# Product-key memory with attention on one core: the sixteenth row of three heads copied row by row by SP and ACT in place of a gather

## The chip, the cores and the metric

The kernel runs on one core of a Trainium2 chip. The metric is the device time of one execution in microseconds; with one core it is that core's time.

## What is computed

`x` is (16, 512, 128), float32, and stays within the kernel as 64 tiles of 128 tokens. First comes a graph layer (`x + gnn(layernorm(x))`, two small products with batch norms), then `x + ffn(layernorm(x))`, where nearly all the time goes. Cut to what matters, for each token and each of 8 heads:

```
kv_scores, indices = _pk(x, Wq_pk, pk_keys)                 # the 16 best of 128 x 128 pairs of keys, softmax
ind = indices + offsets[None, None, :, None]                # head h looks into rows h * 16384 and on
k = jnp.einsum('bnhk,bnhkd->bnhd', kv_scores, keys_table[ind])
v = jnp.einsum('bnhk,bnhkd->bnhd', kv_scores, values_table[ind])
sim = jnp.einsum('bihd,bjhd->bhij', q, k)                   # then causal attention over 512 tokens
out = jnp.einsum('bhij,bjhd->bhid', attn, v)                # then a product with Wo
```

So each token and head needs 16 rows out of a table in HBM. The kernel keeps the keys' and the values' row side by side, so that one row of `table` has 256 floats, 1,024 bytes.

## The kernel before, in words

Unit s is head `h` of tile `t`, s = 8t + h; there are 512 units. A loop over 16 batch elements has 33 iterations c: 32 units and one in which the last unit is finished. Each engine has its own program with its own order, and semaphores tie them.

**POOL** (lines 268 to 280) issues 16 gathers for a unit, one for each k of the 16. A gather takes 128 indices from column k of `row_index[:, h, :]`, one a partition, and brings 128 rows of 1,024 bytes into `rows[:, h % 4, k, :]`. Ahead of a unit POOL waits for `index_ready` (the unit's indices) and `combined` (the unit four before is done with the buffer; `combined` starts at 4). The 16 gathers signal in three groups, `GROUPS`: k 0 to 7 for DVE, 8 to 13 and 14 to 15 for PE.

**DVE**, in iteration c (lines 823 to 866): masks the scores of unit c - 1 and takes their maximum (846, 849), sums rows 0 to 7 with their weights (`combine_part`, 769 to 777), scales the probabilities of unit c - 1 (839, 841), then prepares the indices and weights of unit c + 4: `pick_halves`, `pick_sums` up to `neg_best` (722), and `pack_and_sort` (737 to 764) after ACT's exponential. Line 756 makes `row_index`.

**PE**, in iteration c (538 to 593), in this order: scores of unit c - 1 (545); rows 8 to 13 of unit c, each as a product of a diagonal matrix of weights with the rows (535); the transposes of the probabilities of c - 1 (559); rows 14 and 15 (535, after the wait for the last group at 563); DVE's part through the identity (566), which increments `combined`; the attention of c - 1 (570); the key scores of unit c + 5 (515); the transpose of the new keys and the query product (584, 585); the output product of c - 1 (591).

**ACT**, in iteration c (397 to 438): two of the eight diagonals of unit c + 1 (368), the exponential of the scores of c - 1 (409), three diagonals, a piece of the next tile's front in iterations 0 to 2 of a tile (346, 351, 355), the copy of the transposed probabilities (421), the exponential of unit c + 4 (364), three diagonals, then keys and values out of PSUM once the unit is combined (`k_now` 427, `v_store` 428), the attention (432), the key scores (359), and the turned keys and query (436, 437). A wait that needs a register's value has a small register operation ahead of it (an `ALU_OP`, as at line 358), and line 404's is an instruction of its own, an `EVENT_SEMAPHORE`.

**SP** (lines 238 to 251) loads `x_in` two tiles ahead (244), stores a tile's result (248) and waits for the store's landing (251). `result` and `x_in` have two buffers each.

Of the kernel before, what the change touches and what calls it, by code (L numbers as in the profile page):

```python
# [20 lines left out]
P = 128  # L21
BATCH, SEQ = 16, 512
# [14 lines left out]
NUM_KV = NUM_KEYS * NUM_KEYS  # L37
PAD_TILES = 3
GROUPS = [(0, DVE_ROWS), (DVE_ROWS, TOPK - 2), (TOPK - 2, TOPK)]
LOWEST = -3.4028234e38  # L40
# [13 lines left out]
ROW_BIAS = 128  # L54
LOW_BITS = 15


# [20 lines left out]
def build(nc, x, adj, vecs, w1t, w2t, wqpk_t, keys_t, wq, table, wo, out):  # L78
# [6 lines left out]
    with ExitStack() as ctx:  # L85
# [71 lines left out]
        got_row, got_high = sb("got_row", [P, TOPK], i32), sb("got_high", [P, TOPK], i32)  # L157
        row_index = sb("row_index", [P, HEADS, TOPK], u32)
        weight = sb("weight", [P, HEADS, TOPK])
        weight_sum = sb("weight_sum", [P, 1])  # L160
# [41 lines left out]
        part_ready = sem("part_ready")  # L202
        rows_in = [[sem(f"rows_in{g}_{h}") for h in range(HEADS)] for g in range(len(GROUPS))]
        combined, kv_ready, kq_mm, kq_ready = sem("combined"), sem("kv_ready"), sem("kq_mm"), sem("kq_ready")
        sim_ready, max_ready, probs_exp, probs_ready = (
# [6 lines left out]
        dve_own = sem("dve_own")  # L212
        dve_gate, pool_gate = sem("dve_gate"), sem("pool_gate")

# [3 lines left out]
        @block.sync  # L218
        def _(sp):
            sp.dma_start(adj_sb, adj.rearrange("(m p) n -> p m n", p=P)).then_inc(adj_in, 16)  # L220
            sp.dma_start(vec_sb[:, :], vecs).then_inc(small_in, 16)
            sp.dma_start(w1_sb[:, :], w1t).then_inc(small_in, 16)
            sp.dma_start(w2_sb[:, :, :], w2t).then_inc(small_in, 16)
            with sp.Fori(0, BATCH // 2) as b2_:
                for j in range(2):
                    n = b2_ * 2 + j

                    sp.wait_ge(x_norm_made, n + 1)
                    sp.dma_start(x_batch[:, j, :].rearrange("p (m d) -> p m d", m=TILES),
                                 x_tiles[bass.ds(n * TILES, TILES)].rearrange("m p d -> p m d")  # L230
                                 ).then_inc(x_batch_in[j], 16)
# [6 lines left out]
            with sp.Fori(0, BATCH) as b:  # L238
                for ti in range(TILES):
                    t = b * TILES + ti  # L240

                    sp.wait_ge(x1_stats, t + 2)
                    j = (ti + 1) % 2
                    sp.dma_start(x_in[:, j, :], x_tiles[bass.ds(t + 3, 1)].rearrange("a p d -> p (a d)")
                                 ).then_inc(x_in_ready[j], 16)

                    sp.wait_ge(result_ready, t + 2)
                    sp.dma_start(out_tiles[bass.ds(t, 1)].rearrange("a p d -> p (a d)"), result[:, ti % 2, :]
                                 ).then_inc(out_stored, 16)
                    sp.wait_ge(out_stored, t * 16 + 16)  # L250
                    sp.sem_inc(result_stored, 1)
            for j in range(2):
                sp.wait_ge(x_in_ready[j], 16 * len(range(j, BATCH * TILES + PAD_TILES, 2)))
# [3 lines left out]
        def _(pool):  # L257
# [10 lines left out]
            with pool.Fori(0, BATCH * TILES) as t:  # L268
                for h in range(HEADS):
# [5 lines left out]
                    for g, (first, last) in enumerate(GROUPS):  # L275
                        for k in range(first, last):
                            pool.indirect_dma_start(  # L277
# [6 lines left out]
        def _(act):  # L284
# [81 lines left out]
            def make_diags(h, j, first, last):  # L366
# [3 lines left out]
                if last == PE_ROWS:  # L370
                    one.then_inc(diags_ready, 1)

            make_fold()
            evacuate_fold()
# [22 lines left out]
            with act.Fori(0, BATCH) as b:  # L397
                for c in range(UNITS + 1):
# [12 lines left out]
                    if c < UNITS:  # L411
# [5 lines left out]
                        if h == 2:  # L417
                            front_x2_t(b * TILES + ti + 1, (ti + 1) % 2)
                    if c > 0:
                        act.wait_ge(probs_turned, s)  # L420
                        act.activation(probs_t[:, 0:keys], ps_probs_t[:, 0:keys], ACT.Copy).then_inc(probs_t_ready, 1)  # L421
                    if c < UNITS:
                        candidate_exp(s + PREP_AHEAD)
                        make_diags(hn, jn, 5, PE_ROWS)

                        act.wait_ge(combined, s + RING + 1)
# [6 lines left out]
                    if c < UNITS:  # L433
# [3 lines left out]
                        act.activation(q_t[:, j, :], ps_turn[:, P:2 * P], ACT.Copy,  # L437
                                       scale=float(P) ** -0.5).then_inc(kq_ready, 1)


        @block.tensor
        def _(pe):
# [71 lines left out]
            def score(u, h, j):  # L514
                mm(ps_scores[:, 0:2 * NUM_KEYS], x2_t[:, j, :],  # L515
                   fold[:, h, :, :].rearrange("p s k -> p (s k)"), start=True, stop=True).then_inc(scores_mm, 1)

            make_fold()
            pe.wait_ge(memsets_made, 3)
# [7 lines left out]
            for u in range(SCORES_AHEAD):  # L527
                if u > 0:
                    pe.wait_ge(scores_ready, u)
                score(u, u, 0)  # L530
            pe.wait_ge(attn_w_in, 32)

# [5 lines left out]
            with pe.Fori(0, BATCH) as b:  # L538
                for c in range(UNITS + 1):
# [3 lines left out]
                    if c > 0:  # L543
                        pe.wait_ge(kq_ready, s)
                        mm(ps_sim[:, 0:(tp + 1) * P], q_t[:, jp, :], k_store[:, hp, 0:(tp + 1) * P],  # L545
                           start=True, stop=True).then_inc(sim_ready, 1)
                    if c < UNITS:
                        pe.wait_ge(diags_ready, s + 1)
# [13 lines left out]
                    if c < UNITS:  # L562
                        pe.wait_ge(rows_in[2][h], (b * TILES + ti + 1) * (16 * (GROUPS[2][1] - GROUPS[2][0])))
                        combine(c, PE_ROWS - 2, PE_ROWS)
                        pe.wait_ge(part_ready, s + 1)
# [31 lines left out]
        def _(dve):  # L597
# [134 lines left out]
            def pack_and_sort(u, h):  # L732
# [15 lines left out]
                for p in range(2):  # L748
# [7 lines left out]
                v.tensor_scalar(row_index[:, h, :], got_row[:, :], float(h * NUM_KV - ROW_BIAS), None,  # L756
                                ALU.add).then_inc(index_ready, 1)
                own.add(v.scalar_tensor_tensor(out=weight[:, h, :].bitcast(i32), in0=got[:, 1, :].bitcast(i32),
                                               scalar=(1 << LOW_BITS) - 1, in1=got_high[:, :],
# [56 lines left out]
            for u in range(PREP_AHEAD):  # L816
                pick_halves(u, u % 2)
                pick_sums(u)
                pack_and_sort(u, u)
            dve.wait_ge(mask_made, 2)  # L820
            own.restart()

            with dve.Fori(0, BATCH) as b:
                for c in range(UNITS + 1):
# [19 lines left out]
                    if c > 0:  # L844
# [62 lines left out]
```

## Time and profile before

| | us |
|---|---|
| median of 3 runs | 10,473.16 (10,472.41 to 10,474.22) |
| profiled execution, its own time | 10,455.13 |
| its span | 10,453.3 |
| mean granted TensorE clock of the span | 0.696 of full speed |

The median is 18 us, 0.17%, above the profiled execution. Times in the rows are microseconds from the span's start, or nanoseconds where they say so. PEld is TensorE's weight load, beside PE. Engine names with a q (SPq, ACTq, POOLq) are the engine's sequencer: register operations, waits and the issue of DMAs, which are not counted as busy. "idle before, releaser" is the time in which the engine stood idle ahead of the group and what ended most of it; "issue" means that nothing in the profile held it.

### The profile page before, as it was taken

To read this page: it belongs to the slowest core of one execution; us is meant where nothing else is said; L and a number is where in the kernel's file an instruction comes from. 1 tells how busy PE (TensorE), PEld (TensorE's weight loads), DVE (VectorE), ACT (ScalarE), POOL (GpSimd) and SP (SyncE) were. 2 spreads that over 40 slices of the span, in tenths; PEclk is the share of its full clock that TensorE was granted. 3 is DMA by queue.
4 is the path that set the end of the run, shared out by engine and by line. 5 is a ranking of instruction groups with operands and counts; after the bars stand their busy time and mean duration, and the time that the engine had idled before them with its cause. 6 is when DMAs were issued, how large, how long until landed. Compare 5 with 4: busy or idle time off the path is not lost.

```text
span 10453.3 us, 92679 instructions
## 1 busy us (share of the span) xinstructions
PE 4985.2 (48%) x18140; PEld 3750.2 (36%) x18140; DVE 6468.3 (62%) x31083; ACT 2913.3 (28%) x9670; POOL 7754.5 (74%) x8201
## 2 busy tenths in 40 slices
PE   6444454544444444444444444445444444444444
PEld 3333333333333333333333333333333333333333
DVE  6665665666666666666666666566666665666666
ACT  3222222222222222222222222222222222222222
POOL 2777777777777777777777777777777777777776
PEclk8676666766767667676766767667676676766667
DMA  2333333333333333333333333333333333333333
GB/s 61 106 106 107 106 106 106 106 107 106 107 106 106 107 106 106 106 106 106 106 106 106 107 106 106 106 106 107 106 106 107 106 106 106 106 107 106 106 106 99
DMA packets 422512, 1096.62 MB, mean 105 GB/s; under 512 B 133680, under 2 KB 158896, under 8 KB 421808
## 3 DMA queue, kind: packets, MB, share of 16 engines
q0 software_dynamic: 393216, 1074.27, 35.8%
q1 hardware_dynamic: 28560, 15.15, 0.5%
q8 instruction: 175, 2.87, 0.1%
q14 instruction: 401, 3.28, 0.1%
q10 hardware_dynamic: 160, 1.05, 0.0%
HBM read 1085.74 MB, written 4.19 MB: 104 GB/s over the span
## 4 chain that ended last, share of the span: by engine, by line
POOL 71%; issue 23%; PE 3%; DMA 1%; DVE 0%; POOLq 0%; ACT 0%; DVEq 0%; ACTq 0%
POOL big L277 71%; PE bank L535 2%; DMA big<-table,row_index 1%; PE bank L475 0%; PE bank L502 0%; PE bank L566 0%; PE bank L486 0%; POOLq L271 0%; PE bank L559 0%; DMA keys_sb<-keys_t 0%; POOLq L274 0%; POOLq L272 0%; PE bank L449 0%; ACT big L325 0%; PE bank L457 0%
## 5 line engine op out<-in xcount | busy, mean ns | idle before, releaser
L277 POOL DMA_INDIRECT big<-table,row_index x8192 | 7753.3, 946 | 2678.0 <-issue 2665.2
L535 PE MATMUL bank<-big,diags 128*128 128x256 f32 x8192 | 3140.5, 550 | 4785.4 <-DMA big<-table,row_index 4771.9
L535 PEld LDWEIGHTS bank<-big,diags 128*128 128x128 f32 x8192 | 2250.2, 289 | 5497.8 <-issue 4463.2
L421 ACT ACTIVATE probs_t<-bank 128x512 f32<-128x512 f32 (+3 forms) x512 | 223.7, 437 | 5422.8 <-PE bank L559 5420.3
L772 DVE SCALAR_TENSOR_TENSOR bank<-big,weight,bank 128x256 f32<-128x256 f32 x3072 | 1504.6, 490 | 108.0
L368 ACT ACTIVATE diags<-ident,weight 128x128 f32<-128x128 f32 x4104 | 1349.5, 391 | 39.9 <-issue 39.9
L737 DVE SCALAR_TENSOR_TENSOR code<-sum_exp,picked 128x54 int32<-128x54 int32 x516 | 112.3, 218 | 1475.0 <-ACT sum_exp L364 1467.9
L769 DVE TENSOR_SCALAR bank<-big,weight 128x256 f32<-128x256 f32 x512 | 247.0, 482 | 817.1 <-DMA big<-table,row_index 762.2
L545 PE MATMUL bank<-k_store,q_t 128*128 128x512 f32 (+3 forms) x1024 | 422.4, 496 | 160.9 <-ACT q_t L437 159.8
L670 DVE TENSOR_TENSOR x<-bank,x_in 128x128 f32<-128x128 f32 x65 | 18.9, 291 | 759.9 <-PE bank L508 759.9
L409 ACT ACTIVATE probs<-bank,neg_max 128x512 f32<-128x512 f32 (+3 forms) x512 | 269.7, 527 | 628.1 <-DVE neg_max L849 628.1
L570 PEld LDWEIGHTS bank<-probs_t,v_store 128*128 128x128 f32 x2560 | 405.1, 210 | 49.3 <-ACT probs_t L421 16.1
L570 PE MATMUL bank<-probs_t,v_store 128*128 128x128 f32 x2560 | 406.0, 294 | 11.0 <-ACT probs_t L421 11.0
L559 PE MATMUL bank<-ident,probs 128*128 128x128 f32 x1280 | 269.4, 316 | 268.7 <-DVE probs L841 268.6
L559 PEld LDWEIGHTS bank<-ident,probs 128*128 128x128 f32 x1280 | 200.3, 170 | 372.5 <-DVE probs L841 314.2
L566 PE MATMUL bank<-kv_part,ident 128*128 128x256 f32 x1024 | 333.7, 410 | 0.0
L515 PE MATMUL bank<-fold,x_t 128*128 128x256 f32 x1034 | 326.1, 399 | 13.4 <-ACT scores L359 13.1
L846 DVE TENSOR_TENSOR bank<-bank,causal 128x128 f32<-128x128 f32 x512 | 152.8, 298 | 284.7 <-PE bank L545 279.6
L714 DVE TENSOR_TENSOR cand<-top 128x16 f32<-128x16 f32 (+3 forms) x2580 | 282.2, 176 | 17.7
L694 DVE FIND_INDEX8 top_i<-top,scores 128x8 uint32<-128x128 f32 x1032 | 281.2, 285 | 0.0
L700 DVE FIND_INDEX8 top_i<-top,rest 128x8 uint32<-128x128 f32 x1032 | 281.2, 284 | 0.0
L692 DVE MATCH_REPLACE8 rest<-top,scores 128x128 f32<-128x128 f32 x1032 | 276.9, 276 | 0.0
(120 smaller groups left out, 7283.6 us busy)
## 6 DMA issues: line engine op xcount, KB each, us to landing
big<-table,row_index POOLq DMA_INDIRECT x8192, 2.7
x_in<-x SPq DMA_DIRECT2D x67, 64.0 KB, 2.2
v_store<-x SPq DMA_DIRECT2D x16, 256.0 KB, 2.8
out<-result SPq DMA_DIRECT2D x64, 64.0 KB, 1.9
k_store<-adj SPq DMA_DIRECT2D x1, 1024.0 KB, 10.6
diags<-wqpk_t ACTq DMA_DIRECT2D x1, 512.0 KB, 7.6
keys_sb<-keys_t ACTq DMA_DIRECT2D x1, 512.0 KB, 9.7
wq_sb<-wq SPq DMA_DIRECT2D x1, 512.0 KB, 4.2
```

Source lines behind the costliest of these rows:

```text
L277: pool.indirect_dma_start(out=rows[:, h % RING, k, :], out_offset=None, in_=table, in_offset=bass.IndirectOffsetOnAxis(ap=row_index[:, h, ...
L368: one = act.activation(diags[:, j, k, :], ident[:, :], ACT.Copy, scale=weight[:, h, DVE_ROWS + k:DVE_ROWS + k + 1])
L515: mm(ps_scores[:, 0:2 * NUM_KEYS], x2_t[:, j, :], fold[:, h, :, :].rearrange("p s k -> p (s k)"), start=True, stop=True).then_inc(scores_m ...
L535: mm(ps_kv[:, 0:2 * P], diags[:, c % 2, k, :], rows[:, (c % HEADS) % RING, DVE_ROWS + k, :], start=(k == 0), stop=False)
L545: mm(ps_sim[:, 0:(tp + 1) * P], q_t[:, jp, :], k_store[:, hp, 0:(tp + 1) * P], start=True, stop=True).then_inc(sim_ready, 1)
L559: last = nc.tensor.transpose(ps_probs_t[:, m * P:(m + 1) * P], probs[:, m * P:(m + 1) * P], ident[:, :])
L566: mm(ps_kv[:, 0:2 * P], ident[:, :], kv_part[:, :], start=False, stop=True).then_inc(combined, 1)
L570: last = mm(ps_att[:, 0:P], v_store[:, hp, m, :], probs_t[:, m * P:(m + 1) * P], start=(m == 0), stop=(m == tp))
L694: own.add(v.max_index(top_i[:, p, 0:8], top[:, 0, p, 0:8], sc[:, p, :]))
L700: own.add(v.max_index(top_i[:, p, 8:16], top[:, 0, p, 8:16], rest[:, p, :]))
L714: own.add(v.tensor_tensor(out=cand[:, :, at:at + n * m].rearrange("p q (i j) -> p q i j", i=n), in0=top[:, :, 0, i0:i0 + n].unsqueeze(3).t ...
L772: own.add(v.scalar_tensor_tensor(out=ps_part[:, 0:2 * P], in0=rows[:, r, k, :], scalar=weight[:, h, k:k + 1], in1=ps_part[:, 0:2 * P], op0 ...
```

## The change

For heads 1, 4 and 7 of each tile POOL leaves out the gather of k = 15. Its 128 rows come as 128 DMAs of 1,024 bytes with an address out of a register, one to each partition: from SP for heads 1 and 7, from ACT for head 4. For that DVE also writes the column of 128 byte addresses as floats, PE turns it into a row of one partition, and DVE copies it as integers to `late_index`. SP and ACT read sixteen addresses at a time into registers and issue sixteen DMAs. ACT does so in eight pieces over the three iterations ahead of the unit: three pieces, three and two. The piece places are: 0 ahead of line 421's copy, 1 after the last diagonals and ahead of `k_now`, 2 at the iteration's end after `q_t`. PE waits for the late rows in a wait of its own, ahead of the product with row 15. SP's loop is written over tiles anew: a tile's rows come in the order of heads, with the store of the tile before at head 1 and the load of `x_in` at head 4.

```diff
+SP_HEADS = (1, 7)
+ACT_HEADS = (4,)
+LATE = TOPK - 1
+LATE_LOAD = 16
...
+def late_count(t, h):
+    return t * len(LATE_HEADS) + LATE_HEADS.index(h) + 1
...
+        def fetch_rows(eng, h, first, count):
+            for p0 in range(first, first + count, LATE_LOAD):
+                _, at = nc.values_load_multi_w_load_instructions(
+                    late_index[:, LATE_HEADS.index(h), p0:p0 + LATE_LOAD], engines=[eng.engine],
...
+                for i in range(LATE_LOAD):
+                    p = p0 + i
+                    eng.dma_start(rows[p:p + 1, h % RING, LATE, :].bitcast(mybir.dt.uint8),
+                                  table_bytes[bass.ds(at[i], ROW_BYTES)].unsqueeze(0)).then_inc(late_rows_in[h], 16)
...
+            def fetch_late_rows(t, h):
+                if h not in SP_HEADS:
+                    return
+                sp.wait_ge(late_index_ready, late_count(t, h))
+                sp.sem_inc(sp_gate, 1)
+                sp.wait_ge(combined, t * HEADS + h + 1)
+                sp.sem_inc(sp_gate, 1)
+                fetch_rows(sp, h, 0, P)
...
+            def one_tile(t, i):
+                for h in range(HEADS):
+                    fetch_late_rows(t, h)
+                    if h == 1:
+                        store_result(t - 1, i)
+                    if h == 4:
+                        result_landed(t - 1)
+                        load_x_in(t, i)
...
-                        for k in range(first, last):
+                        for k in range(first, last - (last == TOPK and h in LATE_HEADS)):
                             pool.indirect_dma_start(
...
+            def fetch_late_piece(b, c, piece):
+                for lead, pieces in ((3, (0, 1, 2)), (2, (3, 4, 5)), (1, (6, 7))):
+                    t, h = b * TILES + (c + lead) // HEADS, (c + lead) % HEADS
+                    if h in ACT_HEADS and piece < len(pieces):
+                        if pieces[piece] == 0:
+                            act.wait_ge(late_index_ready, late_count(t, h))
+                            act.sem_inc(act_gate, 1)
+                        fetch_rows(act, h, pieces[piece] * LATE_LOAD, LATE_LOAD)
...
+            def turn_late_index(t, h):
+                if h in LATE_HEADS:
+                    pe.wait_ge(late_column_made, late_count(t, h))
+                    nc.tensor.transpose(ps_late, late_column[:, :], ident[:, :]).then_inc(late_turned, 1)
...
                         mm(ps_sim[:, 0:(tp + 1) * P], q_t[:, jp, :], k_store[:, hp, 0:(tp + 1) * P],
                            start=True, stop=True).then_inc(sim_ready, 1)
+                        turn_late_index(b * TILES + (c + PREP_AHEAD - 1) // HEADS, (c + PREP_AHEAD - 1) % HEADS)
...
-                        combine(c, PE_ROWS - 2, PE_ROWS)
+                        combine(c, PE_ROWS - 2, PE_ROWS - 2 + gathers)
+                        if h in LATE_HEADS:
+                            pe.wait_ge(late_rows_in[h], 16 * P)
+                            pe.sem_clear(late_rows_in[h])
+                            combine(c, PE_ROWS - 1, PE_ROWS)
...
+                if h in LATE_HEADS:
+                    v.tensor_scalar(late_column[:, :], got_row[:, LATE:LATE + 1], float(ROW_BYTES),
+                                    float((h * NUM_KV - ROW_BIAS) * ROW_BYTES), ALU.mult,
+                                    ALU.add).then_inc(late_column_made, 1)
...
+            def copy_late_index(t, h):
+                if h in LATE_HEADS:
+                    dve.wait_ge(late_turned, late_count(t, h))
+                    v.tensor_copy(late_index[:, LATE_HEADS.index(h), :], ps_late).then_inc(late_index_ready, 1)
...
                         v.tensor_reduce(neg_max[:, jp:jp + 1], ps_sim[:, 0:(tp + 1) * P], AX.X, ALU.max,
                                         negate=True).then_inc(max_ready, 1)
+                        copy_late_index(b * TILES + (c + PREP_AHEAD - 1) // HEADS, (c + PREP_AHEAD - 1) % HEADS)
```

## Rows read from the trace of the kernel before

**Rows 1.** The page: busy time of each engine, and the chain that ended last.
```profile
PE 4985.2 (48%) x18140; PEld 3750.2 (36%) x18140; DVE 6468.3 (62%) x31083; ACT 2913.3 (28%) x9670; POOL 7754.5 (74%) x8201
...
POOL 71%; issue 23%; PE 3%; DMA 1%; DVE 0%; POOLq 0%; ACT 0%; DVEq 0%; ACTq 0%
```

**Rows 2.** The page's costliest groups: busy us, mean ns | idle before, releaser.
```profile
L277 POOL DMA_INDIRECT big<-table,row_index x8192 | 7753.3, 946 | 2678.0 <-issue 2665.2
L535 PE MATMUL bank<-big,diags 128*128 128x256 f32 x8192 | 3140.5, 550 | 4785.4 <-DMA big<-table,row_index 4771.9
...
L421 ACT ACTIVATE probs_t<-bank 128x512 f32<-128x512 f32 (+3 forms) x512 | 223.7, 437 | 5422.8 <-PE bank L559 5420.3
```

**Rows 3.** Timeline of POOL, first gathers of two units: start us, us.
```profile
5013.69 0.95 POOL L277 DMA_INDIRECT big<-table,row_index  x1 [0.30 <-PE bank L566]
5014.94 0.95 POOL L277 DMA_INDIRECT big<-table,row_index  x1 [0.30 <-issue]
...
5033.69 0.95 POOL L277 DMA_INDIRECT big<-table,row_index  x1 [0.30 <-issue]
```

**Rows 4.** Busy time of each engine in 160 us, the length of a tile.
```profile
5000.00:5160.00 160.00, 76.39 (x287) 58.22 (x287) 100.02 (x478) 43.91 (x147) 121.10 (x128) 0.70 0.37 106
```

**Rows 5.** Waits of SP: us in total, times, longest us.
```profile
SPq L248 <- DVE result L833: 9139.4, 64, 147.5
SPq L244 <- DVE t_mv L674: 954.5, 64, 54.8
```

**Rows 6.** SP's line 244, a load with its address in a register: ns min/median/max.
```profile
L244 SPq FUSED_REGOPS  x64: 46/51/51, 228.1 to 10316.7; - x64
L244 SPq MOVE x_in<-x x64: 29/29/29, 228.2 to 10316.8; - x64
L244 SPq DMA_DIRECT2D x_in<-x x64: 337/338/348, 228.3 to 10316.9; - x64
```

**Rows 7.** SP's lines 237 (128 rows, fixed address) and 229 (512 rows).
```profile
L237 SPq DMA_DIRECT2D x_in<-x x1: 327/327/327, 172.9 to 172.9; - x1
L229 SPq DMA_DIRECT2D v_store<-x x16: 372/373/394, 3.5 to 107.1; - x16
```

**Rows 8.** Timeline of SP, four DMAs in a row: start us, us.
```profile
107.71 0.35 SPq L232 DMA_DIRECT2D wq_sb<-wq  x1
108.11 0.42 SPq L233 DMA_DIRECT2D wo_sb<-wo  x1
108.58 0.91 SPq L235 DMA_DIRECT2D x_in<-x  x2
```

**Rows 9.** SP's line 248, the store of a result: its landing.
```profile
DMA to landing us min/median/max: 1.5/1.9/3.5
```

**Rows 10.** DMA issues by line: KB each, median us to landing.
```profile
x_in<-x SPq DMA_DIRECT2D x67, 64.0 KB, 2.2
```

**Rows 11.** Timeline around the end of one unit: start us, us.
```profile
3011.30 1.03 PE L535 MATMUL bank<-big,diags 128*128 128x256 f32 x4
...
3012.17 0.59 PE L566 MATMUL bank<-kv_part,ident 128*128 128x256 f32 x2
...
3012.60 0.61 PE L570 MATMUL bank<-probs_t,v_store 128*128 128x128 f32 x4
3012.89 0.35 ACT L427 ACTIVATE k_now<-bank,weight_rsum 128x128 f32<-128x128 f32 x1
...
3013.72 0.39 PE L585 MATMUL bank<-x_t,wq_sb 128*128 128x128 f32 x2
...
3014.47 0.69 ACT L368 ACTIVATE diags<-ident,weight 128x128 f32<-128x128 f32 x2
...
3016.17 0.47 ACT L409 ACTIVATE probs<-bank,neg_max 128x256 f32<-128x256 f32 x1 [1.00 <-DVE neg_max L849]
```

**Rows 12.** ACT's sequencer at lines 358 and 404 in the same stretch.
```profile
L358 ACTq ALU_OP  x1: 35/35/35, 3013.3 to 3013.3; - x1
L404 ACTq EVENT_SEMAPHORE  x1: 17/17/17, 3014.1 to 3014.1; - x1
```

**Rows 13.** A DVE operation of one column (line 722) and PE's transpose load (512).
```profile
L722 DVE TENSOR_SCALAR neg_best<-best x516: 152/154/155, 180.5 to 10433.6; 128x1 f32<-128x1 f32 x172
L512 PEld LDWEIGHTS bank<-ident,x x65: 142/230/232, 173.8 to 10334.9; 128*128 128x128 f32 x65
```

**Rows 14.** ACT's first DMA, at the program's start.
```profile
L287 ACTq DMA_DIRECT2D diags<-wqpk_t x1: 556/556/556, 0.8 to 0.8; - x1
```

**Rows 15.** ACT's sequencer at line 363, from the first iteration.
```profile
L363 ACTq ALU_OP  x16: 35/35/35, 205.4 to 9811.3; - x16
```

**Rows 16.** Timeline of ACT in the first iteration: start us, us.
```profile
208.48 0.48 ACT L346 ACTIVATE y_t<-gnn_out,o_shift,o_scale 128x128 f32 x1
216.48 0.34 ACT L364 ACTIVATE sum_exp<-cand,neg_best 128x54 f32<-128x54 f32 x1 [7.52 <-DVE neg_best L722]
```

More of the change, by code:

```diff
@@ L38 @@
 PAD_TILES = 3
+SP_HEADS = (1, 7)
+ACT_HEADS = (4,)
+LATE_HEADS = sorted(SP_HEADS + ACT_HEADS)
+ACT_PIECES = 8
+LATE = TOPK - 1
+LATE_LOAD = 16
+ROW_BYTES = 4 * 2 * P
 GROUPS = [(0, DVE_ROWS), (DVE_ROWS, TOPK - 2), (TOPK - 2, TOPK)]
@@ L158, in build @@
         row_index = sb("row_index", [P, HEADS, TOPK], u32)
+        late_column = sb("late_column", [P, 1])
+        late_index = sb("late_index", [1, len(LATE_HEADS), P], i32)
         weight = sb("weight", [P, HEADS, TOPK])
@@ L203, in build @@
         rows_in = [[sem(f"rows_in{g}_{h}") for h in range(HEADS)] for g in range(len(GROUPS))]
+        late_column_made, late_turned, late_index_ready = (
+            sem(n) for n in ("late_column_made", "late_turned", "late_index_ready"))
+        late_rows_in = {h: sem(f"late_rows_in{h}") for h in LATE_HEADS}
         combined, kv_ready, kq_mm, kq_ready = sem("combined"), sem("kv_ready"), sem("kq_mm"), sem("kq_ready")
@@ L212, in build @@
         dve_own = sem("dve_own")
-        dve_gate, pool_gate = sem("dve_gate"), sem("pool_gate")
+        dve_gate, pool_gate, sp_gate, act_gate = (sem(n) for n in ("dve_gate", "pool_gate", "sp_gate", "act_gate"))
+        table_bytes = table.rearrange("a b -> (a b)").bitcast(mybir.dt.uint8)
+        ps_late = bank[0][0:1, 2 * NUM_KEYS:2 * NUM_KEYS + P]
+        def fetch_rows(eng, h, first, count):
+            for p0 in range(first, first + count, LATE_LOAD):
+                _, at = nc.values_load_multi_w_load_instructions(
+                    late_index[:, LATE_HEADS.index(h), p0:p0 + LATE_LOAD], engines=[eng.engine],
+                    min_val=0, max_val=(HEADS * NUM_KV - 1) * ROW_BYTES,
+                    skip_runtime_bounds_check_because="an index is h * NUM_KV plus two positions below NUM_KEYS")
+                for i in range(LATE_LOAD):
+                    p = p0 + i
+                    eng.dma_start(rows[p:p + 1, h % RING, LATE, :].bitcast(mybir.dt.uint8),
+                                  table_bytes[bass.ds(at[i], ROW_BYTES)].unsqueeze(0)).then_inc(late_rows_in[h], 16)
         block = ctx.enter_context(nc.Block())
@@ L237, in _ @@
             sp.dma_start(x_in[:, 0, :], x_tiles[2]).then_inc(x_in_ready[0], 16)
[L238 to L251, printed above, removed]
+            def fetch_late_rows(t, h):
[6 more added lines that the diff above has]
+                fetch_rows(sp, h, 0, P)
@@ new lines, in store_result, with result_landed, load_x_in @@
+            def store_result(t, half):
+                sp.wait_ge(result_ready, t + 2)
+                sp.dma_start(out_tiles[bass.ds(t, 1)].rearrange("a p d -> p (a d)"), result[:, half, :]
+                             ).then_inc(out_stored, 16)
+            def result_landed(t):
+                sp.wait_ge(out_stored, t * 16 + 16)
+                sp.sem_inc(result_stored, 1)
+            def load_x_in(t, j):
+                sp.wait_ge(x1_stats, t + 2)
+                sp.dma_start(x_in[:, j, :], x_tiles[bass.ds(t + 3, 1)].rearrange("a p d -> p (a d)")
+                             ).then_inc(x_in_ready[j], 16)
@@ new lines, in one_tile @@
+            def one_tile(t, i):
[6 more added lines that the diff above has]
+                        load_x_in(t, i)
+            for h in range(HEADS):
+                fetch_late_rows(0, h)
+                if h == 4:
+                    load_x_in(0, 1)
+            with sp.Fori(0, (BATCH * TILES - 2) // 2) as t2:
+                for i in range(2):
+                    one_tile(t2 * 2 + 1 + i, i)
@@ L252, in _ @@
+            t = BATCH * TILES - 1
+            one_tile(t, 0)
+            store_result(t, 1)
+            result_landed(t)
             for j in range(2):
@@ L418, in _ @@
                             front_x2_t(b * TILES + ti + 1, (ti + 1) % 2)
+                        fetch_late_piece(b, c, 0)
                     if c > 0:
@@ L424, in _ @@
                         make_diags(hn, jn, 5, PE_ROWS)
+                        fetch_late_piece(b, c, 1)
                         act.wait_ge(combined, s + RING + 1)
@@ L438, in _ @@
                                        scale=float(P) ** -0.5).then_inc(kq_ready, 1)
+                        fetch_late_piece(b, c, 2)
         @block.tensor
@@ L530, in _ @@
                 score(u, u, 0)
+            for u in range(PREP_AHEAD):
+                turn_late_index(0, u)
             pe.wait_ge(attn_w_in, 32)
@@ L562, in _ @@
                     if c < UNITS:
-                        pe.wait_ge(rows_in[2][h], (b * TILES + ti + 1) * (16 * (GROUPS[2][1] - GROUPS[2][0])))
-                        combine(c, PE_ROWS - 2, PE_ROWS)
+                        gathers = GROUPS[2][1] - GROUPS[2][0] - (h in LATE_HEADS)
+                        pe.wait_ge(rows_in[2][h], (b * TILES + ti + 1) * (16 * gathers))
+                        combine(c, PE_ROWS - 2, PE_ROWS - 2 + gathers)
[3 more added lines that the diff above has]
+                            combine(c, PE_ROWS - 1, PE_ROWS)
                         pe.wait_ge(part_ready, s + 1)
@@ L819, in _ @@
                 pack_and_sort(u, u)
+                copy_late_index(0, u)
             dve.wait_ge(mask_made, 2)
```

## The prediction

> **What bounds the kernel now.** I read the page's totals first, then its costliest groups, then the timeline of POOL. POOL is busy 74% of the span and, with its issue gaps, is the chain that ended last [rows 1]. Its one group is the gather: 8,192 of them, 946 ns each, and the idle time before them is issue, hardly a wait [rows 2]. In the timeline a gather starts every 1.25 us, and the unit's first gather is followed 20.0 us later by the next unit's [rows 3]; a tile of eight units is 160.1 us. Everybody else waits for rows: PE for landings (4,772 us) and ACT for PE's transposes [rows 2]. DVE is busy 100 us of 160, so 12.5 us a unit, ACT 44 [rows 4]. SP only waits [rows 5]. So a gather less is worth 1.25 us as long as nothing else takes more than 20 us a unit.
>
> **What goes.** Three gathers a tile, 192 in all: 192 x 1.25 = 240 us. If nothing replaces POOL as the bound, a tile takes 156.4 us and the kernel 10,233.
>
> **What one row costs instead.** 24,576 rows are now one DMA each, issued in order by SP (256 a tile) and ACT (128 a tile). A DMA of SP with an address in a register is a register operation, a MOVE of 29 ns and the DMA, 338 ns [rows 6]. Its size matters little: 128 rows of a fixed address took 327 ns, 512 rows 373 ns [rows 7]; one row may be a little less, and I keep 338. Four DMAs in a row started at 107.71, 108.11, 108.58 and, the fourth, inside the 0.91 us of the last two, so 0.05 us lies between one's end and the next's start [rows 8]. With the MOVE and its gap at 0.06 that is 0.445 us, 7.1 us for sixteen. Before that the sixteen addresses come out of SBUF into registers, which no row shows. Below: four register operations, if one brings four addresses, 0.24 us. Above: four trips as long as the quickest landing of a DMA, 1.5 us [rows 9], 6 us. The nearest row is a register operation, one for each address: 16 x 0.06 = 0.96 us. So a piece of sixteen takes **p = 8.1 us**; the ends are 6.3 us (the shortest DMA's 327 ns and its gap, no MOVE, four operations) and 13.1 us (7.1 + 6). A head is 8p = 65 us.
>
> **Where it lies.** SP issues head 7 and then head 1 of the next tile; the two share its queue: 16p. Per tile SP would be busy 130 us of 156, which fits. But SP may start head 7 only when its indices are there, and those come from the units before. The indices of unit u+4 are made by DVE in iteration u (line 756); the new code turns them on PE and copies them on DVE in iteration u+1, behind the scores of unit u. So head 7's come only when head 3 has been combined and its keys are made, and head 3 stands behind heads 2 and 1, whose rows SP brings last. That makes a ring, once a tile:
>
> 1. SP, heads 7 and 1: 16p = 130 us.
> 2. The last row lands, 2.2 us as x_in's [rows 10]; PE's last product and the one that closes the sum, 1.2 us [rows 11]. PE is in order: until then it is held at `late_rows_in`, and the attention, the scores and the next unit stand behind it. 3.4 us.
> 3. From head 1's sum to head 3's keys, two units. In these ACT has six pieces for head 4: the third of head 1's iteration, three of head 2's, two of head 3's. ACT's sequencer works in order and does not pass an instruction whose wait is open: the ALU_OP at line 358 ran at 3013.3, when PE's L570 before it ended (3013.21), and the EVENT_SEMAPHORE of the next iteration at 3014.1, when L585 ended (3014.11) [rows 11, 12]. So a piece ahead of k_now holds up k_now, and one behind q_t the next exponential. 6p = 49 us. Without pieces the same path takes 1.2 us from k_now to L585's end and 0.7 for two diagonals [rows 11]: 3.8 us for two units. What DVE does beside it, 12.5 us a unit [rows 4], is shorter than two pieces.
> 4. From head 3's k_now to head 7's indices: to the exponential 3.3 us [rows 11], and 0.2 for the copy: 3.5 us.
>
> The ring takes 22p + 10.7 = 188.9 us at p = 8.1, against POOL's 156.4, so POOL waits. Against 160.1 that is 28.8 us a tile over 63 rings, 1,814 us. On the profiled execution's 10,455 us (a span of 10,453.3 and some 2 us around it) that makes 12,269; the median of the runs is 18 us above it, so **12,290 us**.
>
> **What I cost at nothing.** DVE's three multiplies, as long as its 128x1 operation of 0.154 us, and three copies a tile beside 100 us of 160 [rows 4, 13]; PE's three transposes of the sort of L512 [rows 13], behind the scores that DVE waits for. If DVE were the bound, both would cost under 2 us a tile. The store of the result and the load of x_in stand behind head 1's DMAs on SP: a store may now come 65 us later, but DVE needs that buffer again only two tiles on, and x_in is loaded two tiles ahead. POOL moves past nothing. At the start SP's and ACT's DMAs ran together and ACT's took 556 ns [rows 14]; here pieces 0 and 1 overlap SP's late rows, and lie in PE's wait.
>
> **Rivals.**
> *POOL keeps the pace, faster.* This needs 22p + 10.7 under 156.4, so p under 6.6: 0.41 us for a row with its share of the loads, though a DMA with its gap is 0.39 already. For it: a DMA of one row may be far shorter than one of 128, and SP has 10,000 us of waits to give [rows 5]. Against: the size hardly shows in [rows 7]. From p = 6.8 (22p + 10.7 = 160.1) it is no gain. Time 10,233; chance 0.23. Close around p = 6.8, no change: 0.05.
> *ACT's pieces lie beside.* If ACT issued them while its engine waits, as at 205.4 where its sequencer stood 11 us ahead of the exponential of L364 [rows 15, 16], the ring is 16p + 3.4 + two units at DVE's pace, an estimate of 13.5 each from its 12.5 and a microsecond of waits, + 3.5 = 163.5 us: 3.4 x 63 = 214 us more, 10,690. Against: no open wait stood ahead of that ALU_OP, while [rows 11, 12] show the stop. Chance 0.10.
> *The loads are the cost.* If sixteen addresses take 2.4 us, the middle of 0.96 and 6 by ratio, p is 9.5, the ring 219.7 and the time 14,230. Chance 0.14. The Trainium skill (DMA: Bandwidth & Descriptors, "Latency and other measured facts") gives a floor of some 600 ns for a tensor_load; with four loads for sixteen addresses the estimate by that page is also 2.4 us. No row here shows it. The skill (Runtime: NRT & Kernel Launch, "Instruction fetch mechanics") has some 200 ns a register even in bulk, by which the estimate is 3.2 us, p = 10.3 and 15,340 us; its figure is one for loads from HBM, and no row here bears it out.
>
> **How the numbers follow.** My case, the ring with p of 6.9 to 9.2, has 0.48; its own range is 10,600 to 13,800. Slower is 0.48 + 0.14 + 0.10 = 0.72, no change within 0.2% (about what a measurement of this kernel can tell) 0.05, faster 0.23. The range starts at the faster case, 10,220, and ends at 13,900, where most of the loads' case is left out. It is wide, since the rows bound p only within a factor of two and the ring counts p 22 times.
>
> **What would show it.** In the profile of the changed kernel: SP's DMA about 0.34 us and its starts 0.45 apart, 128 in 65 us; sixteen loads under 1 us; PE's longest waits moved from the gathers to SP's rows; POOL idle some 30 us a tile in front of head 5's or a later head's gathers, on `combined`; k_now of heads 2 and 3 some 26 us after the one before. Pieces of 6.5 us and POOL without such idle time would show the faster case; k_now in step with POOL beside late rows would show the second rival; loads above 2 us the third. I am wrong at the root if SP's rows land before PE asks for them although p is 8.1 us, for then the ring is not closed as I say.

## The result and the profile after

The changed kernel takes 10,349.33 us (median of 4 runs, 10,337.18 to 10,365.22) against 10,473.23 (4 runs of the kernel before beside them): a ratio of 0.9882, interval 0.9871 to 0.9894. It is 124 us, 1.2%, faster, about half of the 240 us that POOL gave up. I had forecast 12,290. The profiled execution took 10,365.22 us, with a span of 10,363.4.

The page's first rows and its chain of the kernel after, beside [rows 1] and [rows 2] of the kernel before:

```profile
PE 5224.1 (50%) x18333; PEld 3795.6 (37%) x18333; DVE 6515.1 (63%) x31469; ACT 2954.6 (29%) x9670; POOL 7590.9 (73%) x8009
...
SPq 53%; issue 18%; ACTq 16%; PE 6%; ACT 5%; DMA 1%; DVE 1%; DVEq 0%
SPq L243 41%; ACTq L243 15%; SPq L237 12%; ACT diags L428 2%; DMA big<-table 1%; PE bank L625 1%; ACTq L237 1%; PE bank L615 1%; PE bank L656 1%; PE bank L671 1%; PE bank L670 1%; ACT probs L479 1%; ACT probs_t L492 1%; PE bank L652 1%; PE bank L588 1%
...
L337 POOL DMA_INDIRECT big<-table,row_index x8000 | 7589.6, 949 | 2713.1 <-issue 2576.5
L615 PE MATMUL bank<-big,diags 128*128 128x256 f32 x8192 | 2668.0, 478 | 1995.5 <-DMA big<-table 1876.3
```

POOL is still the busiest engine, and with 192 gathers less a gather costs what it did. But POOL is no longer in the chain at all: the time goes through SP's row DMAs (line 243) and address loads (237), then through ACT's. That is the ring of the prediction. A busy share alone would still have named POOL.

The waits (us in total, times, longest us) say by how little the ring wins:

```profile
PE bank L615 <- DMA big<-table: 1876.3, 128, 28.0
ACT k_now L499 <- PE bank L652: 1640.3, 128, 26.4
POOL big L337 <- DVE row_index L842: 90.6, 135, 2.6
POOL big L337 <- PE bank L652: 46.0, 29, 2.8
```

PE waits for single rows 128 times, which is twice a tile: for heads 1 and 7, SP's two. ACT's k_now waits behind PE as often. POOL's own waits come to 136.6 us, 2.1 a tile. So the ring takes some 158.5 us, with POOL's pace at 156.4; the runs give 160.1 - 124 / 63 = 158.1, the profiled execution 160.1 - 90 / 63 = 158.7.

Next, what one row costs: the sequencers' instructions at lines 237 and 243, ns min/median/max.

```profile
L237 SPq TENSOR_LOAD <-late_index x1024: 1130/1232/1471, 194.6 to 10340.0; - x171
L237 ACTq TENSOR_LOAD <-late_index x512: 1181/1196/1226, 228.5 to 10281.9; - x171
...
L243 SPq MOVE big<-table x16384: 29/29/42, 195.8 to 10346.2; - x200
L243 SPq DMA_DIRECT2D big<-table x16384: 224/228/403, 195.9 to 10346.2; - x200
...
L243 ACTq DMA_DIRECT2D big<-table x8192: 213/213/536, 229.8 to 10288.2; - x200
```

A row's DMA holds SP for 228 ns, where I kept the 338 of [rows 6]; ACT's takes 213. One load brings all sixteen addresses, in 1.23 us. From the start of a load to the end of its sixteenth DMA a piece takes 6.53 us in the mean on SP (median 6.43) and 6.41 on ACT (median 6.34). Below is SP's timeline over two tiles (start us, us):

```profile
1884.15 106.62 SPq L243 DMA_DIRECT2D big<-table  x256
1991.02 0.39 SPq L280 DMA_DIRECT2D out<-result  x1
1992.95 0.36 SPq L289 DMA_DIRECT2D x_in<-x  x1
2045.19 104.16 SPq L243 DMA_DIRECT2D big<-table  x256
2149.53 0.39 SPq L280 DMA_DIRECT2D out<-result  x1
2152.05 0.36 SPq L289 DMA_DIRECT2D x_in<-x  x1
2201.00 4.18 SPq L243 DMA_DIRECT2D big<-table  x13
```

Head 7 of a tile and head 1 of the next are one stretch of 256 DMAs. Then SP has no rows to issue for 53 and 50 us, until the first load of the next head 7's addresses. What happens in that stretch is in ACT's timeline behind the second one (start us, us, [idle before]):

```profile
2153.35 0.37 ACT L499 ACTIVATE k_now<-bank,weight_rsum 128x128 f32<-128x128 f32 x1 [12.63 <-PE bank L652]
...
2156.57 5.01 ACTq L243 DMA_DIRECT2D big<-table  x16
2161.68 0.69 ACT L428 ACTIVATE diags<-ident,weight 128x128 f32<-128x128 f32 x2 [5.97 <-issue]
...
2163.19 0.45 ACTq L243 DMA_DIRECT2D big<-table  x1
2163.73 4.49 ACTq L243 DMA_DIRECT2D big<-table  x15
2168.27 0.28 ACT L492 ACTIVATE probs_t<-bank 128x128 f32<-128x128 f32 x1 [4.51 <-issue]
...
2169.68 5.00 ACTq L243 DMA_DIRECT2D big<-table  x16
2174.73 0.37 ACT L499 ACTIVATE k_now<-bank,weight_rsum 128x128 f32<-128x128 f32 x1 [5.09 <-issue]
...
2195.78 0.37 ACT L499 ACTIVATE k_now<-bank,weight_rsum 128x128 f32<-128x128 f32 x1 [5.09 <-issue]
```

The first k_now is head 1's, 4.0 us after SP's last row was issued; head 2's comes 21.4 us later and head 3's another 21.1. Between two of them lie three pieces of sixteen DMAs. ACT's own idle time ahead of the next operation is "issue", as nothing but its sequencer holds it. DVE's timeline shows the end of the ring, the addresses of head 7:

```profile
2199.28 0.27 DVE L860 CAST late_index<-bank 1x128 int32<-1x128 f32 x1
```

SP's next load started at 2199.8, so 4.0 us after head 3's k_now.

### The profile page after: what moved, and what is told of

It reads as the page before. It is cut to its first block, busy times and chain, and to the rows that moved or that the text cites. A ratio compares the mean times of both kernels' runs of the same rounds, so it can differ in the third digit from the quotient of the medians.

```text
span 10363.4 us, 145303 instructions
## 1 busy us (share of the span) xinstructions
PE 5224.1 (50%) x18333; PEld 3795.6 (37%) x18333; DVE 6515.1 (63%) x31469; ACT 2954.6 (29%) x9670; POOL 7590.9 (73%) x8009
## 4 chain that ended last, share of the span: by engine, by line
SPq 53%; issue 18%; ACTq 16%; PE 6%; ACT 5%; DMA 1%; DVE 1%; DVEq 0%
SPq L243 41%; ACTq L243 15%; SPq L237 12%; ACT diags L428 2%; DMA big<-table 1%; PE bank L625 1%; ACTq L237 1%; PE bank L615 1%; PE bank L656 1%; PE bank L671 1%; PE bank L670 1%; ACT probs L479 1%; ACT probs_t L492 1%; PE bank L652 1%; PE bank L588 1%
## 5 line engine op out<-in xcount | busy, mean ns | idle before, releaser
L337 POOL DMA_INDIRECT big<-table,row_index x8000 | 7589.6, 949 | 2713.1 <-issue 2576.5
L615 PE MATMUL bank<-big,diags 128*128 128x256 f32 x8192 | 2668.0, 478 | 1995.5 <-DMA big<-table 1876.3
L615 PEld LDWEIGHTS bank<-big,diags 128*128 128x128 f32 x8192 | 1949.3, 251 | 2529.1 <-issue 2205.2
L670 PE MATMUL bank<-ident,k_now 128*128 128x128 f32 x512 | 207.0, 404 | 1343.1 <-ACT v_store L500 1343.0
L499 ACT ACTIVATE k_now<-bank,weight_rsum 128x128 f32<-128x128 f32 x512 | 182.9, 357 | 2286.6 <-PE bank L652 1640.3
L656 PE MATMUL bank<-probs_t,v_store 128*128 128x128 f32 x2560 | 535.2, 358 | 304.8 <-ACT probs_t L492 304.8
L625 PE MATMUL bank<-k_store,q_t 128*128 128x512 f32 (+3 forms) x1024 | 592.2, 674 | 102.2 <-ACT q_t L509 70.5
L424 ACT ACTIVATE sum_exp<-cand,neg_best 128x54 f32<-128x54 f32 x516 | 174.6, 338 | 1086.8 <-DVE neg_best L808 1085.0
L588 PE MATMUL bank<-fold,x_t 128*128 128x256 f32 x1034 | 408.6, 486 | 13.5 <-ACT scores L419 13.1
L625 PEld LDWEIGHTS bank<-k_store,q_t 128*128 128x128 f32 x1024 | 217.0, 264 | 231.3 <-ACT q_t L509 230.6
L652 PEld LDWEIGHTS bank<-kv_part,ident 128*128 128x128 f32 x1024 | 278.5, 272 | 61.6
```

The lines of the kernel that those rows point to most:

```text
L337: pool.indirect_dma_start(out=rows[:, h % RING, k, :], out_offset=None, in_=table, in_offset=bass.IndirectOffsetOnAxis(ap=row_index[:, h, ...
L588: mm(ps_scores[:, 0:2 * NUM_KEYS], x2_t[:, j, :], fold[:, h, :, :].rearrange("p s k -> p (s k)"), start=True, stop=True).then_inc(scores_m ...
L615: mm(ps_kv[:, 0:2 * P], diags[:, c % 2, k, :], rows[:, (c % HEADS) % RING, DVE_ROWS + k, :], start=(k == 0), stop=False)
L652: mm(ps_kv[:, 0:2 * P], ident[:, :], kv_part[:, :], start=False, stop=True).then_inc(combined, 1)
L656: last = mm(ps_att[:, 0:P], v_store[:, hp, m, :], probs_t[:, m * P:(m + 1) * P], start=(m == 0), stop=(m == tp))
L670: nc.tensor.transpose(ps_turn[:, 0:P], k_now[:, :], ident[:, :])
```

## The experiments

None leaves out a part of the computation; what differs is who brings which rows, in what order, and with how many loads or DMAs. They ran on three chips, so each is compared with the kernel before on the same chip (10,458.71, 10,455.37 or 10,469.4 us). Those marked as one run have no interval.

**1. SP's heads alone.** Head 4 goes back to POOL:

```diff
-ACT_HEADS = (4,)
+ACT_HEADS = ()
```

> The change without ACT's part: head 4 goes back to POOL's gather, heads 1 and 7 stay with SP. Theory of the ring (SP's two heads, PE's wait, the two units behind head 1 with ACT's pieces in them, and again SP): without ACT's pieces the ring is 2 x 52.4 + 1.8 + 3.4 + two units of about 13.5 + 4 = 141 us a tile, shorter than POOL's 126 gathers, 126 x 1.25 = 157.6 us. So POOL sets the pace again and the time is 10,473 - 64 x 2.5 = 10,313 us, some 36 us under the changed kernel although POOL does 64 gathers more. Rival (POOL is still what counts, and half of the expected gain was lost in it): 64 gathers more cost 80 us, 10,429 us.

Measured: 10,301.49 us against 10,458.71, ratio 0.985 (0.9833 to 0.9866). That is 157 us off the kernel before for 128 gathers less (128 x 1.25 = 160). The chain on its page:

```profile
POOL 73%; issue 24%; PE 2%; DMA 1%; POOLq 0%; DVE 0%; ACT 0%; DVEq 0%; ACTq 0%
```

POOL is the bound again. The kernel has 64 more gathers than the change and is still the faster: ACT's pieces cost more in the ring than their head saves on POOL.

**2. SP's loads twice.** The second eight DMAs of each of SP's pieces use a second load of the same addresses:

```diff
...
+                    if i == LATE_LOAD // 2 and h in SP_HEADS:
+                        at = load(p0)
...
```

> The change with each of SP's loads of sixteen addresses done twice (the second eight DMAs take their addresses from the second load). That adds sixteen loads a tile to SP, 16 x 1.28 = 20.5 us. Theory of the ring: SP's two heads lie in it one behind the other, so every microsecond of theirs comes back: 63 x 20.5 = 1,290 us more, 11,640 us. Rival (SP has time to give: it waits 52 us a tile between head 1 and head 7): 10,349 us, no change.

Measured: 11,678.97 us (one run), 1,220 above the kernel before where the change is 124 below: 1,344 more. That is 21.3 us a tile, or 16 x 1.33.

```profile
L237 SPq TENSOR_LOAD <-late_index x2048: 1131/1232/1472, 197.3 to 11655.8; - x187
```

The loads kept their price (the row is SP's line 237, ns min/median/max), and each of the sixteen added ones came out at the end in full, with a little for the register work around it. Over 60 tiles the stretch from head 7's first load to head 1's last row grew from 106.8 to 127.7 us, while SP's pause behind it stayed as it was (52.0 and 51.5). SP's queue lies on the path that sets the end and has no slack there, though it waits for a third of a tile.

**3. ACT's loads twice**, the same edit with `ACT_HEADS`.

> The change with each of ACT's loads of sixteen addresses done twice, eight loads a tile more, 10.2 us of ACT's sequencer. Theory of the ring: six of the eight pieces lie in it, the other two in PE's wait for head 1's rows: 6 x 1.28 = 7.7 us a tile, 484 us, 10,833 us. Rival (the pieces lie beside ACT's waits): 10,349 us. Rival (ACT's program as a whole is the bound, all eight count): 645 us, 10,994 us.

Measured: 10,972.14 us (one run), 513 above the kernel before where the change is 124 below: 637 more, 10.1 us a tile. So ACT's pieces are in the ring, not beside it. How many of the eight: the total fits eight at 1.25 us as well as six at 1.6. The timeline of ACT decides for six, heads 1 and 2:

```profile
5128.25 0.37 ACT L504 ACTIVATE k_now<-bank,weight_rsum 128x128 f32<-128x128 f32 x1 [23.68 <-PE bank L657]
...
5154.40 0.37 ACT L504 ACTIVATE k_now<-bank,weight_rsum 128x128 f32<-128x128 f32 x1 [6.56 <-issue]
```

From one to the other is 26.15 us in this tile. Over 60 tiles head 1 to head 2 takes 26.7 us where the change took 22.1, and head 2 to head 3 takes 26.0 for 21.3: 9.4 more in the two units. The whole tile grew by the same 9.4 us, from 158.7 to 168.1. So six loads cost 1.57 us each; 6 x 1.57 x 63 = 593 of the 637, and the two profiled executions are 607 apart. The two pieces ahead of head 1 ended 22 and 12 us before SP's last row was issued in the median tile, so PE's wait covers them. A load adds more than its own 1.25 us because the DMA behind it is longer: the first DMA after a load takes ACT 0.45 us (at 2163.19 in the timeline of the change), the others 0.213. With the 0.09 us between load and DMA that is 1.25 + 0.09 + 0.24 = 1.58.

**4. The heads spread.** The same number of heads, further apart:

```diff
-SP_HEADS = (1, 7)
-ACT_HEADS = (4,)
+SP_HEADS = (3, 7)
+ACT_HEADS = (5,)
...
-                    if h == 1:
+                    if h == 3:
                         store_result(t - 1, i)
```

> The same amount of work for every engine, but other heads: SP has 3 and 7, ACT has 5, and the store of the result stands behind head 3's rows. Theory of the ring: SP's heads are four units apart, so between two of them lies one head's 52.4 us, its landing and PE's tail (3.4), and about 4 us to the next head's indices, 60 us against the 78 us that POOL needs for four units. The ring is no longer the bound, POOL is: 125 gathers x 1.25 + 0.2 = 156.4 us a tile and 10,233 us, unless ACT's three pieces of an iteration put its units so far behind that POOL waits. Rival (the loss lies in what the 24,576 small DMAs do to the gathers or to memory, not in where they stand): 10,349 us as the change.

Measured: 10,226.08 us against 10,458.71, ratio 0.9777 (0.9761 to 0.9793): 233 us faster, all but 7 of the 240, and POOL is 73% of the chain. SP's heads are four units apart in both directions, so that one head's 52 us fit where the change needs two in a row.

**5. ACT's head moved by two.** SP stays as the change has it:

```diff
-ACT_HEADS = (4,)
+ACT_HEADS = (6,)
```

> The change with ACT's head 6 in place of 4, SP's heads stay 1 and 7. ACT's pieces then lie in the iterations of heads 3, 4 and 5. Theory of the ring: only the first two pieces still lie between head 1's sum and head 7's indices. The ring is 2 x 52.4 + 2 + 3.8 + 13.5 + about 18 + 6 = 148 us, under POOL's 156.4, so the whole gain comes: 232 us under the kernel before, about 10,230 us. Rival (SP and ACT now issue at the same time and take each other's time): if SP's head grows from 52.4 to more than 57 us the ring is over 157 us again, and the time between 10,250 and 10,450 us.

Measured: 10,223.98 us against 10,455.37, ratio 0.9778 (0.9762 to 0.9794), 231 faster. The page's chain, SP's line 243 and its timeline:

```profile
POOL 73%; issue 24%; PE 1%; POOLq 0%; DVE 0%; DMA 0%; ACT 0%; DVEq 0%; ACTq 0%
```

```profile
L243 SPq DMA_DIRECT2D big<-table x16384: 224/228/419, 196.3 to 10196.3; - x200
```

```profile
4977.87 106.81 SPq L243 DMA_DIRECT2D big<-table  x256
```

SP's 256 DMAs take as long as in the change and are still one stretch (106.9 us in the mean of 60 tiles, for 106.8). But ACT's eight pieces now stand in the iterations of heads 3, 4 and 5. Two of them are ahead of head 3's k_now and so still in the ring; the six behind it lie beside SP's 107 us. Only where ACT's pieces stand was changed, and the whole loss is gone. A lengthening of SP's DMAs by ACT's at the same time, the other reading, is not there: 228 ns here too, and 228 where one of ACT's was issued within 0.4 us of SP's.

**6. ACT's head alone**, `SP_HEADS = ()` with head 4 as it was.

> The change without SP's part: heads 1 and 7 go back to POOL's gather, head 4 stays with ACT. Theory: ACT's pieces make two units 21 us and one some 18 us long, the other five catch up at 13.5; POOL's buffers are four units ahead and take that in. POOL sets the pace with 127 gathers, 80 us under the kernel before, about 10,380 us. Rival (ACT's pieces as such cost the time): with 2 us for each of two units a tile more than POOL, 10,640 us.

Measured: 10,378.46 us against 10,455.37 (one run): 77 faster, of 80 that 64 gathers are worth. Its chain:

```profile
POOL 72%; issue 24%; PE 3%; DMA 1%; DVE 0%; POOLq 0%; ACT 0%; DVEq 0%; ACTq 0%
```

ACT's pieces alone cost nothing either. Only the two in a row do, SP's 105 us and then ACT's six.

**7. The price of a DMA by its rows**, in the kernel before: the load of `x_in` is cut into eight DMAs of 1, 1, 2, 4, 8, 16, 32 and 64 rows.

```diff
...
-                    sp.dma_start(x_in[:, j, :], x_tiles[bass.ds(t + 3, 1)].rearrange("a p d -> p (a d)")
-                                 ).then_inc(x_in_ready[j], 16)
+                    load_split(j, x_tiles[bass.ds(t + 3, 1)].rearrange("a p d -> p (a d)"))
...
```

> The kernel before, with each load of x_in (128 rows of 512 bytes) split in eight DMAs on eight lines: 1, 1, 2, 4, 8, 16, 32 and 64 rows, to measure what a DMA costs SP by its number of rows. If the number of rows sets the price, 1 row takes about 0.23 us and 64 or 128 rows 0.34, with the step somewhere between. If what is cheap in the changed kernel is something else (the form of the address, the single run of 1,024 bytes), all eight take about 0.34 us. The time stays at the kernel before's, since SP only waits there.

Measured: 10,459.0 us (one run) against 10,455.37, so the kernel's time does not feel it. SP's DMAs by line, ns min/median/max, for 1 row (the second of the two), 4, 8, 16, 32 and 64 rows:

```profile
L236 SPq DMA_DIRECT2D x_in<-x x67: 230/234/248, 110.7 to 10322.2; - x67
...
L238 SPq DMA_DIRECT2D x_in<-x x67: 252/253/257, 111.2 to 10323.0; - x67
...
L239 SPq DMA_DIRECT2D x_in<-x x67: 276/277/296, 111.5 to 10323.4; - x67
...
L240 SPq DMA_DIRECT2D x_in<-x x67: 316/321/321, 111.9 to 10323.9; - x67
...
L241 SPq DMA_DIRECT2D x_in<-x x67: 320/321/420, 112.2 to 10324.4; - x67
...
L242 SPq DMA_DIRECT2D x_in<-x x67: 471/507/552, 112.7 to 10324.9; - x67
```

The price climbs from 234 ns at one row to 321 at sixteen and is the same at 32. The last of the eight, with 64 rows, took 507 ns, more than the 338 of all 128 rows by themselves [rows 6]. What comes before a large DMA on the queue seems to count too (the two of 128 rows that follow others in [rows 8] took 0.91 us together, the one by itself in [rows 7] 327 ns), but no run separates this. Sixteen DMAs of one row behind each other, as in the change, stay at 228 ns. [rows 7] compare 128 rows with 512, both beyond this climb, and so could not show it.

**8. Four heads**, `SP_HEADS = (1, 5)` and `ACT_HEADS = (3, 7)`.

> Four heads in place of three: SP has 1 and 5, ACT has 3 and 7. Theory: with SP's heads four units apart its ring is 52.4 + 3.4 + about 6 us a half tile, 62 us, against POOL's half tile of 77.6 us; ACT's eight pieces in three of each four units make those units 21 us, but the fourth 13.5, together about 75 us, just under POOL. So POOL sets the pace with 124 gathers, 155.2 us a tile: some 310 us under the kernel before, about 10,150 us. Rival (ACT's sequencer becomes the bound): at 80 us a half tile 10,460 us, no gain over the kernel before.

Measured: 10,272.65 us against 10,455.37, ratio 0.9826 (0.981 to 0.9843), 183 faster where I had expected some 310: a miss. The page's chain, then k_now in ACT's timeline:

```profile
ACTq 38%; DVE 23%; issue 16%; ACT 14%; PE 9%; SPq 0%; DMA 0%; DVEq 0%; another core or an unknown queue 0%
```

```profile
4991.39 0.35 ACT L499 ACTIVATE k_now<-bank,weight_rsum 128x128 f32<-128x128 f32 x1
...
5011.62 0.37 ACT L499 ACTIVATE k_now<-bank,weight_rsum 128x128 f32<-128x128 f32 x1 [5.40 <-issue]
...
5033.15 0.37 ACT L499 ACTIVATE k_now<-bank,weight_rsum 128x128 f32<-128x128 f32 x1 [4.92 <-issue]
...
5055.15 0.37 ACT L499 ACTIVATE k_now<-bank,weight_rsum 128x128 f32<-128x128 f32 x1 [5.14 <-issue]
...
5069.65 0.35 ACT L499 ACTIVATE k_now<-bank,weight_rsum 128x128 f32<-128x128 f32 x1
```

With two heads on ACT the pieces fill three of every four units, and the four take 78.3 us (20.2, 21.5, 22.0, 14.5), where POOL needs half of 160.1 - 5, 77.6, and I had assumed 75 (my own terms, three units of 21 and one of 13.5, add up to 76.5). The chain of ACT, DVE and PE is now the bound.

**9. Four heads, two of them shared.** The heads are those of experiment 8. ACT brings five pieces of heads 3 and 7, and SP the last 48 rows:

```diff
...
+SP_FROM = 5 * 16
...
-                if h not in SP_HEADS:
+                if h not in LATE_HEADS:
...
-                fetch_rows(sp, h, 0, P)
+                first = 0 if h in SP_HEADS else SP_FROM
+                fetch_rows(sp, h, first, P - first)
...
-                for lead, pieces in ((3, (0, 1, 2)), (2, (3, 4, 5)), (1, (6, 7))):
+                for lead, pieces in ((3, (0, 1)), (2, (2, 3)), (1, (4,))):
```

> Four heads as in e5_four, where ACT's pieces made a half tile 78.6 us: heads 3 and 7 are now shared, ACT copies rows 0 to 79 in five pieces (two, two and one an iteration, none behind q_t) and SP rows 80 to 127. Theory: ACT's half tile falls by three pieces of 6.4 us to some 60 to 72 us, SP is busy 2 x 52.4 + 6 x 6.5 = 144 us of POOL's 155.2, and no ring is longer than POOL's pace. So POOL sets it with 124 gathers: 308 us under the kernel before, about 10,150 us. Rival (SP, at 93%, becomes late for one of its four stretches, as SP's heads 1 and 7 were in the change): a tile over 156.4 us, 10,220 us or more.

Measured: 10,156.82 us against 10,469.4, ratio 0.9702 (0.9686 to 0.9718): 313 us faster of the 320 that 256 gathers are worth. Its chain:

```profile
POOL 73%; issue 24%; PE 1%; POOLq 0%; DVE 0%; DMA 0%; ACT 0%; DVEq 0%; ACTq 0%
```

It beats both kernels, and POOL is the bound again. Whether more rows could follow the same way was not tried; SP has little room left, as its two waits in the loop (for `late_index` and for the result) come to 524 us in all, some 8 a tile.

## Why the prediction was wrong

I forecast a slower kernel, and it is faster. The measured 10,349 lies in the range of 10,220 to 13,900 only because I let the range begin at the faster case; my own case began at 10,600.

**The bound and the gain of a gather less: right.** Every version in which POOL is the chain gained 1.20 to 1.23 us for each gather left out (157 / 128, 231 / 192, 313 / 256), for the 1.25 of [rows 3].

**The ring: right, and shown.** It runs as the prediction lists it: SP's two heads without slack (experiment 2), the last row and PE's tail, six of ACT's eight pieces (3), head 3's keys and head 7's addresses. It opens when either share is taken out (1, 6), put elsewhere (5) or spread (4). The chain's engines, SP's queue and then ACT's, are the ring's.

**What failed is the step "What one row costs instead": the size of p.** I wrote "Its size matters little ... one row may be a little less, and I keep 338". It is 228, a third less, and most of the difference lies below sixteen rows, where no row of before stood (experiment 7). The sixteen addresses went the other way, 1.23 us for 0.96. So p is 6.53 us on SP and 6.41 on ACT, for 8.1. The ring counts it 22 times: 16 x 1.57 + 6 x 1.69 = 35.3 us a tile too much. At 63 rings that is some 2,220 us, more than the whole miss of 1,941.

**The fixed terms were too short, and that decided the rest.** With the right p the formula, 16 x 6.53 + 6 x 6.41 + 10.7, gives 104.5 + 38.5 + 10.7 = 153.7 us, under POOL's 156.4, and I should have said 10,233. The ring of the profile is 5.0 us longer. Over 60 tiles the means are:

| step | predicted form, with the measured p | measured |
|---|---|---|
| SP's two heads | 104.5 | 52.7 + 52.3 |
| between them | 0 | 1.8 |
| last row to head 1's k_now | 3.4 | 3.8 |
| to head 3's k_now, two units | 38.5 + 3.8 | 22.1 + 21.3 |
| to head 7's first load | 3.5 | 4.8 |
| sum | 153.7 | 158.7 (its parts are rounded) |

Thus a part of the gain was lost by a ring 2 us above POOL's pace, and each of its small terms counted. The 1.8 us between SP's heads I had not thought of. SP's loop covers two tiles, and at its end, in every second tile, the branch of line 305 stood at 1935.5 and the next instruction at 1938.3:

```profile
L305 SPq COMPARE_BRANCH  x1: 50/50/50, 1935.5 to 1935.5; - x1
L305 SPq FUSED_REGOPS  x1: 73/73/73, 1938.3 to 1938.3; - x1
```

In the tiles without the jump the gap is 0.36 us. What SP does in these 2.7 us the profile does not say, and I did not try it.

**The rivals.** "POOL keeps the pace" had its price right: pieces under 6.6 us in the mean, as it asked. By its own account of what it needs it would have come true, but for the fixed terms; the time landed between it and no change. "ACT's pieces lie beside" fell: experiment 3 added 10.1 us a tile, and without ACT's pieces POOL was the bound again (experiment 1). "The loads are the cost" fell: 1.23 us for sixteen, not 2.4. The Trainium skill (DMA: Bandwidth & Descriptors, "Latency and other measured facts") has a floor of some 600 ns for a tensor_load; the load agrees with that, at 1,130 ns and more, and my four loads were the error, since one instruction brings all sixteen. The Trainium skill (Runtime: NRT & Kernel Launch, "Instruction fetch mechanics") has some 200 ns a register, by which I had estimated 3.2 us. The trace differs: out of SBUF a register cost 1,232 / 16 = 77 ns.

**What I cost at nothing** stayed so: DVE does 100.3 us in a tile of 155.8 us and 101.1 in one of 161.0, as the windows of the two tiles of SP's timeline show (its length; busy us of PE, PEld, DVE, ACT and POOL, each with its instructions; granted clock, DMA share, GB/s), and no engine waits for the store or the load behind SP's heads:

```profile
1882.92:2043.96 161.04, 82.92 (x304) 60.19 (x303) 101.05 (x485) 46.47 (x150) 122.00 (x129) 0.73 0.39 109
2043.96:2199.76 155.80, 79.67 (x291) 58.90 (x290) 100.33 (x485) 45.70 (x152) 117.96 (x125) 0.73 0.39 109
```

Of the signs I had named, POOL's idle time is there but 2.1 us a tile, and mostly on `row_index`, not on `combined`: DVE, held in the ring, is late with the indices a little before the buffers are.

## What to carry to other kernels

Where work moves to another queue, look for the ring that it closes, count in it every piece that stands ahead of the next link, and then move pieces to places that the ring does not count: experiments 4 and 5 added 107 to 109 us to the change's 124 by the choice of heads alone. Price a small DMA by a row with the same number of rows, and if there is none, say that the nearest row is of another shape and widen the range downwards for it. When the sum of a ring comes within a few us of the bound beside it, its fixed terms decide, and they are read from the rows of the stretch one by one, loop jumps included.

## What the hardware showed that I had not expected

- A DMA of one row with its address in a register holds SP's sequencer for 228 ns and ACT's for 213, one of 16 or 32 rows holds SP's for 321, one of 128 rows by itself for 338, but one of 64 rows behind seven others for 507. The first DMA behind a load of addresses is longer, 0.26 us on SP and 0.45 on ACT. The Trainium skill (DMA: Bandwidth & Descriptors, "Why a DMA increments its semaphore by 16 and not by 1") says that such a DMA runs on the largest number of engines, up to 16, that divides the slowest dimension of both its sides as the instruction carries it, that each of these engines posts one increment of the semaphore, and that the sequencer itself adds the rest to 16. The packets of SP's queue agree: experiment 7 has 31,776 and the kernel before 28,560, 48 more for each of 67 loads. With the rows as that dimension the eight DMAs of a load post 1 + 1 + 2 + 4 + 8 + 16 + 16 + 16 = 64 increments, and the single DMA of before posts 16. The climb from four to sixteen rows ends where the number of engines stops growing; that the one makes the other, no run here shows, and the 507 ns of 64 rows are not explained by it.
- SP and ACT issuing at the same time hardly lengthened each other's DMAs: in experiment 5 the medians are 228 and 214 ns for those with one of the other's within 0.4 us and 227 and 213 for the rest, and the means differ by 6 ns at most.
- One load brings sixteen registers from SBUF in 1.13 to 1.47 us.
- The end of SP's loop over two tiles costs 2.7 us, from the end of its branch to the next instruction.
